# Attention inside a transformer layer: score tiles in two rings of three banks, narrow products side by side, maxima turned on VectorE

## The chip, the cores and the metric

One core of a Trainium2 chip runs the whole layer in one launch. The metric is the device time in microseconds (us). Three runs of the kernel before gave 2074.88, 2077.77 and 2079.16 us. The profiled execution, from which every row below comes, took 2075.48 us, of which 2073.7 us lie between its first and last instruction.

## The reference

Four sequences of 1024 tokens, width 512, 16 heads of 32. The layer is a gated cross-attention and a gated feed-forward part:

```
x = x + tanh(g_xattn) * attention(layernorm(x), ctx, ctx)
x = x + tanh(g_ffn)   * ffn(layernorm(x))

scores = einsum('bhsd,bhtd->bhst', qh, kh) / sqrt(32)
attn   = softmax(scores, axis=-1)
out    = einsum('bhst,bhtd->bhsd', attn, vh)
```

The feed-forward part (512 to 2048 and back) rounds its values to a grid and is not touched here. The softmax needs, for each query, the maximum of its scores over all 1024 keys, the exponentials, and their sum.

## The kernel before, in words

The kernel has three parts in time: projections of q, k and v (`project_pass`), attention (`attend_pass`, which shares its block with the projections, so that they overlap), then the output projection and the feed-forward part.

**Units of the attention.** A *half* is 512 queries of four heads of one sequence: 8 halves per sequence, 32 in all. A half takes 8 *steps*, one per 128 keys, so there are 256 steps (`BSTEPS` is 64 per sequence). Every score is computed twice. First in tiles of 128 queries x 512 keys for the maximum (`scores_for_max`, line 189, 32 tiles per half): VectorE reduces each tile to its row maxima (`maxima`, line 200). This runs 10 steps ahead (a half of 32 tiles and `AHEAD` = 8 tiles). The 16 columns of negated maxima of a half (`mneg`, line 204) are then turned by a TensorE transpose (line 194), split by VectorE into a high and a low part (`m_hi`, `m_lo`, lines 210 and 212), and SyncE copies the two into rows 96 and 97 of the stacked q tile by DMA (`put_rows`, line 175). There the second computation of the scores, 128 keys x 512 queries (`scores`, line 770), takes them in as two more contraction rows, against ones in k. ScalarE exponentiates the result (line 696) into `probs`, a ring of four steps. TensorE multiplies v by the exponentials (`weigh_v`, line 786, four heads, each with 32 output rows), and multiplies ones by the sum of two steps' exponentials (`weigh_ones`, line 811, four heads of 32 rows, half the queries per step), after GpSimd has added the two steps (line 660). In a step TensorE issues four max tiles, four score tiles, four narrow products of v and four narrow products of ones; in fp32 each narrow product stands as two instructions in the records.

**The end of a half.** ScalarE copies the numerator (line 702) and the denominator (line 706) out of PSUM; VectorE inverts the denominator in eight pieces of 64 columns, one per step (line 732); GpSimd multiplies (line 665); SyncE stores (line 619).

**Order.** Every engine's order is written by hand (`step` in each block), waits are semaphores. TensorE's order in a step is: two score tiles, max tile, two score tiles, max tile, four products of v, max tile, four products of ones, max tile (lines 816 to 837). In one step of each half the transpose takes a place. The max tiles alternate between two banks (line 189, `n % 2`), so a tile waits until the one two before it has been reduced (line 188). The score tiles lie in two pairs of banks, each pair read by one exponential of 1024 columns. Batches run in a hardware loop on each engine: three passes of the loop (lines 841, 750, 718, 683, 646), and the last batch written out.

**The projections** use four banks in turn for their products (`PBANKS`), 12 tiles per chunk of 512 tokens, 8 chunks, and in the last three chunks max tiles of the first half and a quarter are put between them (`MAX_AFTER`). The first half's maxima are turned after product tile 4 of the last chunk and split after tile 5 (`TURN_AFTER`). SyncE's queue holds, in order: copying the rows of half 0, loading q and k of head group 1, the last stores, loading v of group 1 and q, k, v of group 2, copying the rows of half 1, loading group 3 (lines 635 to 645).

Of the kernel before, what the change touches and what calls it, by code (L numbers as in the profile page):

```python
# [95 lines left out]
QK_LOADS = 3 * (SB + 1)  # L96

# [6 lines left out]
class Lead:  # L104
# [4 lines left out]
    def __init__(self, nc, ctx, q_hi, q_lo, k_hi, k_lo, v_in):  # L109
# [9 lines left out]
        self.m_hi = m.sb("m_hi", [GH * QT, P], F32R)  # L119
        self.m_lo = m.sb("m_lo", [GH * QT, P], F32R)  # L120
        self.sm_ps = [m.ps(f"sm{i}") for i in range(2)]
# [8 lines left out]
        self.mT_done = m.sem("mT_done")  # L130
        self.m_hi_done = m.sem("m_hi_done")
        self.m_lo_done = m.sem("m_lo_done")
        self.rows_in = m.sem("rows_in")
# [7 lines left out]
        self.inv_done = m.sem("inv_done")  # L141
        self.o_done = m.sem("o_done")
# [28 lines left out]
    def put_rows(self, sp, b, h):  # L171
        g, half = place(h)
        sp.wait_ge(self.m_lo_done, HALVES * b + h + 1)
        for r, src in ((0, self.m_hi), (1, self.m_lo)):
            sp.dma_start(words(self.qs[g][STACK + r:STACK + r + 1, half]), words(src[:])).then_inc(self.rows_in, DMA)

    def scores_for_max(self, pe, b, n):
        nc = self.nc
        h, i = divmod(n, MTILES)
        g, half = place(h)  # L180
        j, r = divmod(i, QT * SB)
        st, th = divmod(r, SB)
# [6 lines left out]
        nc.tensor.matmul(self.sm_ps[n % 2][:], self.qs[g][0:STACK, half, j, st * P:(st + 1) * P],  # L189
                         self.ks[g][0:STACK, j, th * NT:(th + 1) * NT], start=True, stop=True).then_inc(self.sm_done, 1)  # L190

    def turn_maxima(self, pe, b, h):
        pe.wait_ge(self.mneg_done, HALVES * b + h + 1)
        self.nc.tensor.transpose(self.sm_ps[1][0:GH * QT, 0:P], self.mneg[:], self.ident[:]).then_inc(self.mT_done, 1)

    def maxima(self, dve, b, n):
# [3 lines left out]
        nc.vector.tensor_reduce(self.mx2[h % 2][:, i // SB, i % SB:i % SB + 1], self.sm_ps[n % 2][:],  # L200
# [5 lines left out]
    def split_maxima(self, dve, b, h):  # L206
        nc = self.nc
        n = HALVES * b + h + 1
        dve.wait_ge(self.mT_done, n)
# [9 lines left out]
PBANKS = 4  # L219
# [4 lines left out]
             PNCH - 1: (1, 1, 1, 1, 0, 1, 1, 1, 1, 1, 1, 2)}  # L224
TURN_AFTER = 4
# [10 lines left out]
def project_pass(nc, lead, block, x, ctxT, wqT, wkT, wvT, bq, bk, bv, q_hi, q_lo, k_hi, k_lo, v_out):  # L236
# [6 lines left out]
    with ExitStack() as ctx:  # L243
# [139 lines left out]
        def _(act):  # L383
# [32 lines left out]
            act.sem_inc(lead.exp_done, 2)  # L416
            act.sem_inc(lead.o_read, 1)
            act.sem_inc(lead.den_read, 1)
# [12 lines left out]
        def _(dve):  # L431
# [42 lines left out]
            def maxima(c, n):  # L474
                if isinstance(c, int):
                    if c == NCH - 1 and n == TURN_AFTER + 1:
                        lead.split_maxima(dve, 0, 0)
                    for tile in max_tiles(c, n):
                        lead.maxima(dve, 0, tile)

# [36 lines left out]
        def _(pe):  # L517
            def tile(c, n, products):
# [4 lines left out]
                if isinstance(c, int):  # L523
                    if c == NCH - 1 and n == TURN_AFTER:
                        lead.turn_maxima(pe, 0, 0)
# [32 lines left out]
            pe.sem_inc(lead.pv_done, PS)  # L558
            pe.sem_inc(lead.ones_done, 2)
# [9 lines left out]
def attend_pass(nc, lead, block, inputs_read, store_rest, oT):  # L569
    with ExitStack() as ctx:  # L570
# [10 lines left out]
        den = [m.sb(f"den{i}", [P, NT]) for i in range(2)]  # L581
        o_fin = [m.sb(f"o_fin{i}", [P, NT]) for i in range(2)]
        st_ps = [ctx.enter_context(nc.psum_tensor(f"att_st{i}", [P, 2, NT], F32)) for i in range(2)]
# [14 lines left out]
        inv_done = lead.inv_done  # L598
        o_done = lead.o_done
# [16 lines left out]
        def _(sp):  # L616
# [29 lines left out]
            with sp.Fori(0, BATCH - 1) as b:  # L646
                batch(b, True)
            batch(BATCH - 1, False)
            sp.wait_ge(rows_in, 2 * DMA * HALVES * BATCH)
# [4 lines left out]
        def _(pool):  # L654
            def add_pair(b, q):

                pool.wait_ge(ones_done, PAIRS * b + q + 1)
                pool.wait_ge(exp_done, 2 * BSTEPS * b + 4 * q + 6)
# [3 lines left out]
            def normalise(b, h):  # L662
                pool.wait_ge(o_stored[h % 2], DMA * (GROUPS * b + h // 2 + 1))
                pool.wait_ge(inv_done, HALVES * b + h + 1)
# [18 lines left out]
            with pool.Fori(0, BATCH - 1) as b:  # L683
                batch(b)
            batch(BATCH - 1)

        @block.scalar
        def _(act):
            def exps(b, s):
                for p in range(2):  # L690
                    act.wait_ge(st_done, 2 * BSTEPS * b + 2 * s + p + 1)
                    if p == 0:
# [3 lines left out]
                    nc.scalar.activation(probs[:, s % PS, 2 * p:2 * p + 2], st_ps[p][:], ACT.Exp,  # L696
# [7 lines left out]
            def read_denominator(b, h):  # L704
                act.wait_ge(ones_done, PAIRS * b + KT // 2 * (h + 1) + 2)
                nc.scalar.copy(den[h % 2][:], den_ps[:]).then_inc(den_read, 1)  # L706

            def step(b, s):
# [4 lines left out]
                if s >= KT and s % KT == ONES_LAG - 1:  # L713
                    read_denominator(b, s // KT - 1)
# [3 lines left out]
            with act.Fori(0, BATCH - 1) as b:  # L718
                for s in range(4, BSTEPS + 4):
                    step(b, s)  # L720
            for s in range(4, BSTEPS + 4):
                step(BATCH - 1, s)

        @block.vector
        def _(dve):
            E8 = NT // KT

            def invert(b, h, e):

                if e == 0:  # L730
                    dve.wait_ge(den_read, HALVES * b + h + 2)
                ins = nc.vector.reciprocal(den[h % 2][:, e * E8:(e + 1) * E8], den[h % 2][:, e * E8:(e + 1) * E8])  # L732
                if e == KT - 1:
                    ins.then_inc(inv_done, 1)

            BEFORE = KT + ONES_LAG
            def step(b, s):
                turn = s % KT == KT - 2 and exists(b, s // KT + 1, HALVES)
                for k in range(PER):
                    if k == 1 and turn:  # L740
                        lead.split_maxima(dve, b, s // KT + 1)
                    if k == turn and s >= BEFORE:
                        invert(b, (s - BEFORE) // KT, (s - BEFORE) % KT)
                    n = MTILES + AHEAD + PER * s + k
                    if exists(b, n, BTILES):
                        lead.maxima(dve, b, n)

            for s in range(BEFORE):
                step(0, s)
            with dve.Fori(0, BATCH - 1) as b:  # L750
                for s in range(BEFORE, BSTEPS + BEFORE):
                    step(b, s)
            for s in range(BEFORE, BSTEPS + BEFORE):
                step(BATCH - 1, s)

        @block.tensor
        def _(pe):
            def scores(b, s, p):
# [3 lines left out]
                if isinstance(b, int) and b == 0 and s < BSTEPS and s % (SB * KT) == 0 and p == 0:  # L762
                    pe.wait_ge(rows_set, 2 + g)
                if isinstance(b, int) and b == 0 and s == 0 and p == 1:
                    pe.wait_ge(pj_free, over - 2)
                if kt == 0 and p == 0:
                    pe.wait_ge(rows_in, 2 * DMA * (HALVES * b + h + 1))
                pe.wait_ge(exp_done, 2 * BSTEPS * b + 2 * s + p + 1)
                for j in (2 * p, 2 * p + 1):
# [862 lines left out]
```

## Time and profile before

| part of the profiled execution | us |
|---|---|
| device time of the execution | 2075.48 |
| span, first to last instruction | 2073.7 |
| projections, until the first score tile | 0 to 303.61 |
| attention, until TensorE's last product of it | 303.61 to 1300.13 |
| gap on TensorE before the next part | 1300.13 to 1317.00 |
| output projection and feed-forward | 1317.00 to 2073.7 |

Over the span TensorE (PE) is busy 1986.0 us (96%), VectorE (DVE) 1559.7 us (75%), ScalarE (ACT) 1059.5 us (51%), GpSimd (POOL) 976.0 us (47%). A busy share is an average over parts with different limits, and matmul ends are modelled, so what one matmul costs is best read from the distance between the starts of two.

### The profile page before, as it was taken

What the parts mean: (1) busy time and instruction counts of PE and PEld (TensorE: products, weight loads), DVE (VectorE), ACT (ScalarE), POOL (GpSimd) and SP (SyncE); (2) the same over time, 40 slices, a digit from 0 to 9 for tenths busy, and PEclk for the clock granted to TensorE, in tenths of its full rate; (3) what the DMA queues carried; (4) which work ended last, traced back from release to release, by engine and by line L of the source; (5) the groups of instructions that cost most, each with busy time, mean ns of one, the idle gap of its engine ahead of it and who ended that gap; (6) DMA issues with size and microseconds to landing.
All of it is one profiled execution on the core that took longest, in us unless ns stands there. A gap on an engine that the chain in (4) does not pass through costs nothing. (4 is left out here: it accounts for less than half of the span.)

```text
span 2073.7 us, 31961 instructions
## 1 busy us (share of the span) xinstructions
PE 1986.0 (96%) x10594; PEld 1251.4 (60%) x10594; DVE 1559.7 (75%) x2595; ACT 1059.5 (51%) x1398; POOL 976.0 (47%) x405
## 2 busy tenths in 40 slices
PE   7999999999999999999999999687899999999997
PEld 6888874444444444444444444465688888888886
DVE  6455657787767787777877875587779888888876
ACT  3232225555545555455555556355656556557554
POOL 1000007566656666566666667587234334334332
PEclk9999999999999999999999999899899999999999
DMA  6749367033303333123333000797101101101110
GB/s 248 262 163 317 139 200 157 7 83 83 78 24 66 83 83 80 37 56 78 83 82 78 12 12 12 237 339 270 67 1 62 61 0 61 61 3 57 62 41 22
DMA packets 117718, 200.20 MB, mean 97 GB/s; under 512 B 7632, under 2 KB 41424, under 8 KB 117584
## 3 DMA queue, kind: packets, MB, share of 16 engines
q1 hardware_dynamic: 117584, 198.48, 33.2%
q8 instruction: 76, 1.25, 0.3%
q14 instruction: 58, 0.48, 0.1%
HBM read 122.43 MB, written 75.50 MB: 95 GB/s over the span
## 5 line engine op out<-in xcount | busy, mean ns | idle before, releaser
L200 DVE TENSOR_REDUCE att_mx<-att_sm 128x1 f32<-128x512 f32 x1024 | 670.9, 675 | 206.4 <-PE att_sm L189 206.1
L660 POOL TENSOR_TENSOR att_psum<-att_probs 128x2048 f32<-128x2048 f32 x127 | 582.2, 4584 | 404.4 <-PE att_den L811 351.5
L696 ACT ACTIVATE att_probs<-att_st 128x1024 f32<-128x1024 f32 x512 | 497.4, 1022 | 428.0 <-PE att_st L770 367.2
L189 PE MATMUL att_sm<-att_ks,att_qs 96*128 96x512 f32 x1024 | 453.0, 449 | 5.7 <-DVE att_mx L200 5.4
L1375 POOL TENSOR_TENSOR ffn_a<-ffn_a,ffn_v 128x512 f32<-128x512 f32 x128 | 219.9, 1718 | 385.0 <-DVE ffn_v L1396 385.0
L189 PEld LDWEIGHTS att_sm<-att_ks,att_qs 96*128 96x128 f32 x1024 | 190.0, 188 | 343.1 <-DVE att_mx L200 221.1
L770 PE MATMUL att_st<-att_qs,att_ks 98*128 98x512 f32 x1024 | 324.5, 400 | 6.8 <-issue 4.5
L786 PE MATMUL att_o<-att_probs,att_vg 128*32 128x512 f32 x2048 | 276.6, 612 | 0.1
L770 PEld LDWEIGHTS att_st<-att_qs,att_ks 98*128 98x128 f32 x1024 | 194.8, 191 | 45.0 <-issue 11.0
L1318 ACT ACTIVATE ffn_g<-ffn_v,ffn_lower_bias 128x512 f32<-128x512 f32 x128 | 93.1, 728 | 233.9 <-DVE ffn_v L1396 233.9
L1529 PE MATMUL ffn_h<-ffn_x_hi,wf_hi 128*128 128x512 f32 x512 | 205.2, 401 | 4.3 <-DVE ffn_x_lo L1450 4.3
L1545 PE MATMUL ffn_acc<-wf_lo,ffn_y 128*128 128x512 f32 x512 | 203.1, 397 | 0.0
L1545 PE MATMUL ffn_acc<-wf_hi,ffn_y 128*128 128x512 f32 x512 | 202.4, 395 | 0.0
L1529 PE MATMUL ffn_h<-ffn_x_lo,wf_hi 128*128 128x512 f32 x512 | 202.3, 395 | 0.0
L1529 PE MATMUL ffn_h<-ffn_x_hi,wf_lo 128*128 128x512 f32 x512 | 201.7, 394 | 0.0
L811 PE MATMUL att_den<-att_psum,att_ones 128*32 128x256 f32 x2032 | 162.4, 392 | 0.0
L732 DVE RECIPROCAL att_den<-att_den 128x64 f32<-128x64 f32 x256 | 136.2, 538 | 27.3 <-ACT att_den L706 22.3
L1406 DVE TENSOR_TENSOR ffn_g<-ffn_g 128x512 f32<-128x512 f32 x128 | 104.9, 819 | 64.7 <-ACT ffn_g L1319 64.7
L378 POOL TENSOR_TENSOR prj_rstd<-prj_mv,prj_eps_half 128x4 f32<-128x4 f32 x8 | 1.6, 201 | 246.4 <-DVE prj_mv L454 246.4
L1529 PEld LDWEIGHTS ffn_h<-ffn_x_hi,wf_hi 128*128 128x128 f32 x512 | 97.2, 190 | 27.0 <-DVE ffn_x_lo L1450 4.4
L1529 PEld LDWEIGHTS ffn_h<-ffn_x_lo,wf_hi 128*128 128x128 f32 x512 | 96.7, 189 | 24.9
L1529 PEld LDWEIGHTS ffn_h<-ffn_x_hi,wf_lo 128*128 128x128 f32 x512 | 96.7, 189 | 22.6
(135 smaller groups left out, 2699.2 us busy)
## 6 DMA issues: line engine op xcount, KB each, us to landing
att_qs<-q_hi SPq DMA_DIRECT2D x64, 256.0 KB, 9.9
att_ks<-k_hi SPq DMA_DIRECT2D x32, 512.0 KB, 9.8
prj_ct<-in_ctxT SPq DMA_DIRECT2D x8, 1024.0 KB, 9.6
prj_xt<-in_x SPq DMA_DIRECT2D x8, 1024.0 KB, 11.8
k_hi<-prj_kh SPq DMA_DIRECT2D x8, 1024.0 KB, 5.0
k_lo<-prj_kl SPq DMA_DIRECT2D x8, 1024.0 KB, 7.1
v<-prj_vt SPq DMA_DIRECT2D x8, 1024.0 KB, 4.4
att_qs<-q_lo SPq DMA_DIRECT2D x32, 256.0 KB, 8.3
```

Source lines behind the costliest of these rows:

```text
L189: nc.tensor.matmul(self.sm_ps[n % 2][:], self.qs[g][0:STACK, half, j, st * P:(st + 1) * P], self.ks[g][0:STACK, j, th * NT:(th + 1) * NT], ...
L200: nc.vector.tensor_reduce(self.mx2[h % 2][:, i // SB, i % SB:i % SB + 1], self.sm_ps[n % 2][:], AX_X, ALU.max).then_inc(self.sm_read, 1)
L660: nc.gpsimd.tensor_tensor(psum[q % 2][:], probs[:, slot], probs[:, slot + 1], ALU.add).then_inc(sum_done, 1)
L696: nc.scalar.activation(probs[:, s % PS, 2 * p:2 * p + 2], st_ps[p][:], ACT.Exp, scale=SCALE).then_inc(exp_done, 1)
L732: ins = nc.vector.reciprocal(den[h % 2][:, e * E8:(e + 1) * E8], den[h % 2][:, e * E8:(e + 1) * E8])
L770: mm = nc.tensor.matmul(st_ps[p][:, j % 2], ks[g][0:MROWS, j, kt * P:(kt + 1) * P], qs[g][0:MROWS, half, j], start=True, stop=True)
L786: mm = nc.tensor.matmul(o_ps[j * DH:(j + 1) * DH], vg[g][:, kt, j * DH:(j + 1) * DH], probs[:, s % PS, j], start=(kt == 0), stop=(kt == KT ...
L811: mm = nc.tensor.matmul(den_ps[j * DH:(j + 1) * DH, cols], ones[:], psum[q % 2][:, j, cols], start=first and part == 0, stop=last and part ...
L1375: nc.gpsimd.tensor_tensor(a[:, b], a[:, b], v[:, b], ALU.subtract).then_inc(f_done, 1)
L1406: nc.vector.tensor_tensor(g1[:, b], g1[:, b], g0[:, b], ALU.subtract).then_inc(d_done, 1)
L1529: mm = nc.tensor.matmul(h_ps[s % HB][:], lhsT, rhs, start=(j == 0), stop=(j == len(products) - 1))
L1545: mm = nc.tensor.matmul(acc[t][:], lhsT, rhs, start=(f == 0 and j == 0), stop=(f == KF - 1 and j == len(products) - 1))
```

## The change

- The max tiles lie in a ring of three banks, the score tiles in another ring of three banks, each tile in a bank of its own; both rings start anew with each half (`i % RING`, `back(i)` gives the distance to the last use of the bank). The projections keep three banks of four.
- TensorE's order in a step: max tile, score tile, four times over, then the four products of v, then the four products of ones.
- ScalarE takes four exponentials of 512 columns per step in place of two of 1024.
- The maxima are split where they stand, one query per partition, and turned by a VectorE transpose in blocks of 32x32; SyncE copies them with four DMAs in place of two. The TensorE transpose is gone. The turning follows directly on the last maximum.
- The denominator is read from PSUM by a VectorE transpose (in place of ScalarE's copy), inverted in 16 columns, and spread back by a second transpose (in place of eight reciprocals of 64 columns).
- The loops over batches are written out on all engines.
- In the last projection chunk one max tile follows each product tile.

```diff
+RING = 3
+SCORES = GH * KT
+def back(i):
+    return RING if i >= RING else i + 1 + (SCORES - 1 - i) % RING
...
-        sp.wait_ge(self.m_lo_done, HALVES * b + h + 1)
-        for r, src in ((0, self.m_hi), (1, self.m_lo)):
-            sp.dma_start(words(self.qs[g][STACK + r:STACK + r + 1, half]), words(src[:])).then_inc(self.rows_in, DMA)
+        sp.wait_ge(self.m_turned, HALVES * b + h + 1)
+        for w in range(P // DH):
+            sp.dma_start(words(self.qs[g][STACK:MROWS, half]).rearrange("r j (s u) -> r (j s) u", u=P)[:, :, w * DH:(w + 1) * DH],
+                         self.m_rows[w * DH:(w + 1) * DH]).then_inc(self.rows_in, DMA)
...
-        if i == 1 and not (isinstance(b, int) and HALVES * b + h == 0):
-            pe.wait_ge(self.m_lo_done, HALVES * b + h)
-        if not (isinstance(b, int) and BTILES * b + n < 2):
-            pe.wait_ge(self.sm_read, BTILES * b + n - 1)
+        if not (isinstance(b, int) and BTILES * b + n < RING):
+            pe.wait_ge(self.sm_read, BTILES * b + n - back(i) + 1)
...
-        nc.vector.tensor_copy(self.m_hi[:], self.sm_ps[1][0:GH * QT, 0:P]).then_inc(self.m_hi_done, 1)
+        nc.vector.tensor_copy(self.m_parts[:, 0], self.mneg[:]).then_inc(self.m_hi_done, 1)
         dve.wait_ge(self.m_hi_done, n)
-        nc.vector.tensor_tensor(self.m_lo[:], self.sm_ps[1][0:GH * QT, 0:P], self.m_hi[:].bitcast(F32),
-                                ALU.subtract).then_inc(self.m_lo_done, 1)
+        nc.vector.tensor_tensor(self.m_parts[:, 1], self.mneg[:], words(self.m_parts[:, 0]), ALU.subtract).then_inc(self.m_lo_done, 1)
+        dve.wait_ge(self.m_lo_done, n)
+        if not (isinstance(b, int) and HALVES * b + h == 0):
+            dve.wait_ge(self.rows_in, P // DH * DMA * (n - 1))
+        nc.vector.transpose(self.m_rows[:], words(self.m_parts[:]).rearrange("p r c -> p (r c)")).then_inc(self.m_turned, 1)
...
-PBANKS = 4
+PBANKS = 3
-             PNCH - 1: (1, 1, 1, 1, 0, 1, 1, 1, 1, 1, 1, 2)}
-TURN_AFTER = 4
+             PNCH - 1: (1, 1, 1, 1, 1, 1, 1, 1, 1, 1, 1, 1)}
...
+                for j in range(GH):
+                    act.wait_ge(st_done, GH * (BSTEPS * b + s) + j + 1)
+                    if j == 0:
                         act.wait_ge(pv_done, BSTEPS * b + s + 1)
                         act.wait_ge(sum_done, PAIRS * b + s // 2 + 1)
+                    nc.scalar.activation(probs[:, s % PS, j], st_ps[(GH * s + j) % SCORES % RING][:], ACT.Exp,
+                                         scale=SCALE).then_inc(exp_done, 1)
...
+            def spread(b, h):
+                dve.wait_ge(ones_done, PAIRS * b + KT // 2 * (h + 1) + 2)
+                dve.wait_ge(o_done, HALVES * b + h + 1)
+                nc.vector.transpose(den[h % 2][:], den_ps[:]).then_inc(den_read, 1)
+            def invert(b, h):
+                dve.wait_ge(den_read, HALVES * b + h + 2)
+                dve.wait_ge(inv_done, HALVES * b + h)
+                nc.vector.reciprocal(inv[:], den[h % 2][:].rearrange("p (c w) -> p c w", w=DH)[:, :, 0:1]).then_inc(inv_short, 1)
+            def gather(b, h):
+                dve.wait_ge(inv_short, HALVES * b + h + 1)
+                nc.vector.transpose(den[h % 2][:].rearrange("p (c w) -> p c w", w=DH),
+                                    inv[:].broadcast_to([P, NT // DH, DH])).then_inc(inv_done, 1)
+            DIVIDE = {(0, 0): spread, (0, 2): invert, (1, 2): gather}
...
+                for j in range(GH):
+                    for n in tiles[j:j + 1]:
+                        lead.scores_for_max(pe, b, n)
+                    if exists(b, s, BSTEPS):
+                        scores(b, s, j)
                 if s >= 1 and exists(b, s - 1, BSTEPS):
                     weigh_v(b, s - 1)
-                for n in tiles[1:3] if turn else tiles[2:3]:
-                    lead.scores_for_max(pe, b, n)
                 if s >= ONES_LAG:
                     weigh_ones(b, (s - ONES_LAG) // 2, s % 2)
-                for n in tiles[3:4]:
-                    lead.scores_for_max(pe, b, n)
...
-            with pe.Fori(0, BATCH - 1) as b:
+            for b in range(BATCH):
                 for s in range(ONES_LAG, BSTEPS + ONES_LAG):
                     step(b, s)
```

The same is done to the loops of the other four engines.

## Rows read from the trace of the kernel before

**Rows 1.** Busy time of each engine (with instructions), clock, DMA share, by stretch
```profile
303.61:335.93 32.32, 28.27 (x154) 12.76 (x153) 24.14 (x38) 16.28 (x17) 19.35 (x5) 1.00 0.96 242
335.93:1274.00 938.07, 929.56 (x5765) 419.93 (x5766) 731.93 (x1280) 498.00 (x538) 590.17 (x151) 0.99 0.28 60
```
**Rows 2.** Groups of instructions, 340 to 1290 us: busy, mean ns, idle before
```profile
L200 DVE TENSOR_REDUCE att_mx<-att_sm 128x1 f32<-128x512 f32 x950 | 621.4, 675 | 197.2 <-PE att_sm L189 197.0
L660 POOL TENSOR_TENSOR att_psum<-att_probs 128x2048 f32<-128x2048 f32 x122 | 559.3, 4584 | 350.0 <-PE att_den L811 347.7 <-ACT att_probs L696 2.3
L696 ACT ACTIVATE att_probs<-att_st 128x1024 f32<-128x1024 f32 x489 | 474.8, 1022 | 409.8 <-PE att_st L770 349.0 <-POOL att_psum L660 60.4
```
**Rows 3.** Timeline (start us, us, what), TensorE in one step, and two reductions of VectorE
```profile
807.17 0.63 PE L770 MATMUL att_st<-att_qs,att_ks 98*128 98x512 f32 x2
...
807.88 0.63 PE L770 MATMUL att_st<-att_qs,att_ks 98*128 98x512 f32 x2
...
808.44 1.22 DVE L200 TENSOR_REDUCE att_mx<-att_sm 128x1 f32<-128x512 f32 x2
...
808.67 1.07 PE L786 MATMUL att_o<-att_probs,att_vg 128*32 128x512 f32 x8
809.67 0.50 PE L189 MATMUL att_sm<-att_ks,att_qs 96*128 96x512 f32 x1
810.09 0.64 PE L811 MATMUL att_den<-att_psum,att_ones 128*32 128x256 f32 x8
810.66 0.50 PE L189 MATMUL att_sm<-att_ks,att_qs 96*128 96x512 f32 x1
811.00 0.39 PE L770 MATMUL att_st<-att_qs,att_ks 98*128 98x512 f32 x1
```
**Rows 4.** Timeline of TensorE, one of the last ten steps, without max tiles
```profile
1288.62 1.20 PE L770 MATMUL att_st<-att_qs,att_ks 98*128 98x512 f32 x4
1289.74 1.06 PE L786 MATMUL att_o<-att_probs,att_vg 128*32 128x512 f32 x8
...
1291.17 0.50 PE L770 MATMUL att_st<-att_qs,att_ks 98*128 98x512 f32 x1
```
**Rows 5.** Timeline of TensorE, starts of the score tiles around a turned half
```profile
799.36 0.64 PE L770 MATMUL att_st<-att_qs,att_ks 98*128 98x512 f32 x2
...
803.35 0.63 PE L770 MATMUL att_st<-att_qs,att_ks 98*128 98x512 f32 x2
```
**Rows 6.** TensorE's waits: us in total, times, longest
```profile
PE att_sm L189 <- DVE att_mx L200: 5.4, 4, 2.0
PE att_st L770 <- issue: 4.5, 2, 2.3
```
**Rows 7.** By stretch as in rows 1, around the two loop ends
```profile
560.00:620.00 60.00, 55.67 (x329) 24.53 (x329) 42.42 (x75) 27.61 (x30) 34.46 (x9) 0.94 0.18 40
820.00:880.00 60.00, 55.90 (x323) 24.70 (x322) 41.61 (x74) 27.89 (x31) 32.21 (x9) 0.91 0.16 38
```
**Rows 8.** Timeline, turning of the first two halves and what waits for it
```profile
279.70 0.19 DVE L204 TENSOR_REDUCE att_mneg<-att_mx 128x16 f32<-128x32 f32 x1
...
285.64 0.62 SPq L175 DMA_DIRECT2D att_qs<-att_m_hi  x1
...
335.93 0.73 PE L770 MATMUL att_st<-att_qs,att_ks 98*128 98x512 f32 x2 [2.29 <-DMA att_qs<-att_m_lo]
```
**Rows 9.** Row copies (L175, att_m_lo) between 400 and 1250 us, 27 of them
```profile
DMA to landing us min/median/max: 1.8/1.9/3.6
```
**Rows 10.** Timeline, end of the attention
```profile
1300.20 0.59 ACT L706 COPY att_den<-att_den 128x512 f32<-128x512 f32 x1 [1.99 <-PE att_den L799]
1300.82 3.43 DVE L732 RECIPROCAL att_den<-att_den 128x64 f32<-128x64 f32 x8 [10.56 <-ACT att_den L706]
```
**Rows 11.** Timeline, product tile 3 of the first chunk and VectorE freeing tiles
```profile
22.61 0.39 PE L521 MATMUL prj_pj<-prj_c_hi,prj_w_hi 128*128 128x512 f32 x1
...
23.94 2.07 DVE L471 SCALAR_TENSOR_TENSOR prj_kl<-prj_pj,prj_bqk,prj_kh 128x512 fp32r<-128x512 f32 x3
```

More of the change, by code:

```diff
@@ L475, in maxima @@
                 if isinstance(c, int):
-                    if c == NCH - 1 and n == TURN_AFTER + 1:
-                        lead.split_maxima(dve, 0, 0)
                     for tile in max_tiles(c, n):
                         lead.maxima(dve, 0, tile)
+                        if tile == MTILES - 1:
+                            lead.turn_maxima(dve, 0, 0)
             def chunk(i, par, more):
@@ L581, in attend_pass @@
         den = [m.sb(f"den{i}", [P, NT]) for i in range(2)]
+        inv = m.sb("inv", [P, NT // DH, 1])
         o_fin = [m.sb(f"o_fin{i}", [P, NT]) for i in range(2)]
-        st_ps = [ctx.enter_context(nc.psum_tensor(f"att_st{i}", [P, 2, NT], F32)) for i in range(2)]
+        st_ps = [m.ps(f"st{i}") for i in range(RING)]
         o_ps = m.ps("o")
@@ L598, in attend_pass @@
         inv_done = lead.inv_done
+        inv_short = lead.inv_short
         o_done = lead.o_done
@@ L645, in _ @@
             lead.put_rows(sp, 0, 2)
[L646 to L649, printed above, removed]
+            for b in range(BATCH):
+                batch(b, b < BATCH - 1)
+            sp.wait_ge(rows_in, P // DH * DMA * HALVES * BATCH)
             for i in range(2):
@@ L682, in _ @@
                     pool.wait_ge(rows_set, q + 1)
-            with pool.Fori(0, BATCH - 1) as b:
+            for b in range(BATCH):
                 batch(b)
-            batch(BATCH - 1)
         @block.scalar
@@ L746, in step, with scores @@
                         lead.maxima(dve, b, n)
+                        if n % MTILES == MTILES - 1:
+                            lead.turn_maxima(dve, b, n // MTILES)
             for s in range(BEFORE):
                 step(0, s)
-            with dve.Fori(0, BATCH - 1) as b:
+            for b in range(BATCH):
                 for s in range(BEFORE, BSTEPS + BEFORE):
                     step(b, s)
-            for s in range(BEFORE, BSTEPS + BEFORE):
-                step(BATCH - 1, s)
         @block.tensor
         def _(pe):
-            def scores(b, s, p):
+            def scores(b, s, j):
                 h, kt = divmod(s, KT)
                 g, half = place(h)
-                if isinstance(b, int) and b == 0 and s < BSTEPS and s % (SB * KT) == 0 and p == 0:
+                i = GH * kt + j
+                first = isinstance(b, int) and b == 0
+                if first and s < BSTEPS and s % (SB * KT) == 0 and j == 0:
                     pe.wait_ge(rows_set, 2 + g)
-                if isinstance(b, int) and b == 0 and s == 0 and p == 1:
+                if first and s == 0 and j == 2:
                     pe.wait_ge(pj_free, over - 2)
[L766 to L769, printed above, removed]
-                    mm = nc.tensor.matmul(st_ps[p][:, j % 2], ks[g][0:MROWS, j, kt * P:(kt + 1) * P],
-                                          qs[g][0:MROWS, half, j], start=True, stop=True)
-                mm.then_inc(st_done, 1)
+                if i == 0:
+                    pe.wait_ge(rows_in, P // DH * DMA * (HALVES * b + h + 1))
+                if not (first and GH * s + j < RING):
+                    pe.wait_ge(exp_done, GH * (BSTEPS * b + s) + j - back(i) + 1)
+                nc.tensor.matmul(st_ps[i % RING][:], ks[g][0:MROWS, j, kt * P:(kt + 1) * P],
+                                 qs[g][0:MROWS, half, j], start=True, stop=True).then_inc(st_done, 1)
             def weigh_v(b, s):
```

70 lines of the change are left out of this document (17 added, 53 removed).

## The prediction

> **What bounds the kernel now.** I read the table of stretches first. From 335.93 to 1274 us, the attention behind its first eight steps, TensorE is busy 929.6 of 938.1 us at a clock of 0.99, VectorE 731.9, GpSimd 590.2, ScalarE 498.0 [rows 1]. Then the groups with their idle time: VectorE's reductions, GpSimd's additions and ScalarE's exponentials each stand idle ahead of their work, waiting for TensorE (197.0, 347.7 and 349.0 us) [rows 2], while TensorE waits for VectorE 5.4 us in all and for "issue" 4.5 us [rows 6]. So TensorE's own sequence sets the time. As matmul ends are modelled, I read it from starts in the timeline: the two neighbouring score-tile rows at 807.17 and 811.00 are one step, 3.83 us [rows 3].
>
> The step's parts, from the starts in [rows 3]. Wide after wide: 807.17 to 807.88 is 0.71 us for three wide matmuls, 0.237 each. Wide to narrow: 807.88 to 808.67 is 0.79 for three wide, 0.08 over 0.71 (call it D). The four v products and what it takes to come back to a wide tile: 808.67 to 809.67, 1.00. The four ones products of half the columns: 810.09 to 810.66, 0.57. The difference, 0.43 us for 256 columns, doubles to 0.86 for 512; so each narrow group holds about 0.14 us beside its columns (E). The first wide after a narrow group, to a wide: 810.66 to 811.00, 0.34, 0.10 over 0.237 (U). Sum from 807.17: 0.71 + 0.79 + 1.00 + 0.42 + 0.57 + 0.34 = 3.83. The reader is to see that the step loses nothing to a wait, but time to going from wide to narrow and back twice in a step.
>
> **TensorE's new step.** All eight wide come first, v and ones follow one another. The last ten steps of before, which have no max tiles, already have v and ones side by side: four score tiles 1288.62 to 1289.74, 1.12 us, then v and ones 1289.74 to 1291.17, 1.43 us [rows 4]. That is 0.86 + 0.43 + 0.14: one E, nothing between the two. Four more wide at 0.237 on top: 1.12 + 0.95 + 1.43 = 3.50 us. A D, an E and a U are gone, 0.33 us per step. Steps 8 to 245 have max tiles: 238 x 0.33 = 78.5 us saved. If v and ones side by side were to cost the whole E after all, it would be 238 x 0.19 = 45; I take 3.50, as the rows show it.
>
> **Do the readers keep up?** In the new step, with the first max tile at 0, wide tiles start at 0, 0.34, 0.58 and so on; the fourth max tile at about 1.53, the fourth score tile at 1.76. In a ring of three the fourth needs the bank of the first. A reduction starts some 0.5 us behind its tile's start and takes 0.675 [rows 2]: free at 1.2; two in a row take 1.22, 0.61 each [rows 3]. The first exponential starts at 0.8; 1024 columns take 1.022 [rows 2] and a copy of 512 takes 0.59 [rows 10], so I take 0.59 for 512: free at 1.4. Both are in time, by about 0.3 us. In all, ScalarE has 4 x 0.59 = 2.4 us per step (2.0 before), VectorE 4 x 0.61 = 2.4, both of 3.50, GpSimd 4.58 of the 7.0 us of two steps. Cost nothing; without that cover, rival B.
>
> **The turning of the maxima.** The TensorE transpose goes: a step with it lasts 803.35 - 799.36 = 3.99 [rows 5], 0.16 over 3.83, times 30 = 4.8 saved. On VectorE the last maximum is now followed by four small dependent operations (negated maxima, high, low, turn). The 128x16 one takes 0.19 [rows 8]; with their waits I estimate 0.25 each. In the same step the second denominator transpose (one reduction's length, below) stands ahead of the last two reductions. So VectorE, which would be done at 0.54 + 4 x 0.61 + 0.07 = 3.05 us, is free at 3.05 + 0.61 + 4 x 0.25 = 4.6, and the next step's first reduction (due at 3.50 + 0.54) starts 0.5 late; the fourth max tile waits some 0.25 us. Bounds 0 to 0.9. 30 x 0.25 = 7.5 us added.
>
> **The denominator.** No row shows a VectorE transpose. The nearest of the same tile: a reduction of 128x512 from PSUM, 0.675 us [rows 2]; the far end: eight reciprocals over 512 columns, 3.43 us [rows 10]. I take 0.68, the row that it is nearest to in form. At the Trainium skill's rate (Vector Engine (DVE) Microarchitecture Reference, "The reshape front-end and per-opcode configuration": the 32x32 transpose is pipelined to one element per cycle and lane) it would be much the same; no row here shows it. The first transpose stands ahead of a step's first reduction; the denominator is ready as the step before ends, so it runs from 0.1 to 0.8, and the reduction ends at 1.5, where the fourth max tile is due at 1.53: just in time, 0 added (bounds 0 to 3 us per half). Reciprocals leave VectorE; as it waited for TensorE, that frees nothing. At the very end, though, they are on the path: copy 0.59 and 3.43 [rows 10] become two transposes and a short inversion, 1.7: 2.3 saved.
>
> **SyncE and the rows.** Rows are turned about 1.1 us into the seventh step of the half before. Four issues at 0.62 [rows 8] and 1.9 to landing [rows 9] make 4.4; the score tiles that wait for them come 6.2 us later. Covered, by 1.8 us. Ahead of them in SyncE's queue stands the store of a half two earlier, whose product GpSimd finishes just before; behind them the loads of q and k, which wait for nothing new.
>
> **The loops.** Two loop ends cost TensorE 4.5 us on its own and 3.9 at VectorE's (2.0 and 1.9 of the 5.4) [rows 6], 8.4 together; the third pass runs into the written-out batch without one. Behind each the granted clock drops to its lower level: 60 x 0.06 + 60 x 0.09 = 9.0 us lost [rows 7]. Written out, both go: 17.4 us. The other way it could cost: code of four batches is fetched where a loop's code was; the first pass and the last batch already run through without such a wait [rows 6]. Bounds 0 and 17.4; I take 17.4.
>
> **The first eight steps.** Step 8 starts at 335.93, held by the DMA of half 1's rows [rows 8], in a stretch with DMA 0.96 busy [rows 1]. Faster steps gain nothing there: TensorE is ready at about 330 and waits longer. But half 0 is now turned on its last maximum, at 280 and not ahead of 285.64 [rows 8], and the loads behind it start some 4 us earlier. I let rows 1 land, and step 8 start, 3.4 us earlier (bounds 0 and 6).
>
> **The last ten steps** have no max tiles, so the fourth score tile meets the ring: first exponential 0.54 to 1.13, fourth tile at 1.18 and not at 0.81: 0.39 x 10 = 3.9 added. **Three product banks:** tile 3 of the first chunk started at 22.61, but VectorE frees tile 0 only at 23.94 + 0.7 [rows 11]: 2.1 us added; with a drop of the clock behind it 3.8. The later chunks' nearest tile has over a microsecond of slack by the same comparison.
>
> **The sum.** -78.5 - 4.8 + 7.5 - 17.4 - 3.4 + 3.9 - 2.3 + 2.1 = -92.9 us, from the profiled execution's 2075.48: 1982.6. The median of the runs shown lies 2.3 above that execution, so 1985.
>
> **Rivals.**
> B, the readers' rings hold TensorE. Every wide matmul now waits for a reader, with 0.3 us of slack at the fourth; ScalarE takes four instructions for two. For: two engines of three already at 0.7 of the step. Against: all were idle waiting for TensorE [rows 2]. If their latency is 0.4 to 0.5 longer than I read, each step loses 0.1 to 0.2: 24 to 48 us, 2009 to 2033. By the Trainium skill (TensorE: Matmul & The Clock Gate, "A second HAM failure mode: psum-queue depth-cycling") short idles between groups that cycle through PSUM banks let the clock fall again and again; in the rows the clock falls only by stalls of about 2 us [rows 7].
> C, the rows come late (slower than before). Four scattered DMAs behind one another; one copy took up to 3.6 to land [rows 9]. From 1.8 us of extra time on, TensorE stalls at each half. For the whole gain to go it takes 93 / 31 = 3.0 us per half, of which the lower clock is some 1.3 to 1.7 as at the loop ends; so rows that are 3.5 us later than I have them. At 5 us late: 3.2 + 1.5, 31 times, 2130. A transpose that costs as much as the reciprocals, 3.4 us, does the same: 2.5 us of stall twice a half, some 2140.
> D, it doesn't do what it says: v and ones side by side keep their E (45 in place of 78.5) and the written-out code waits for its fetch where the loop did: 2035.
> E, the turn and the tail cost nothing and the rows of half 1 come 6 us earlier: 1971 or less.
>
> **Chances.** Forecast 0.60 (its own range 1972 to 2003), B 0.19, D 0.06, C 0.05, E 0.10. For 8 in 10 I leave out most of C, D and the lower part of E: 1969 to 2022. A change of 0.2%, 4 us, is about what a measurement can tell from none. Faster 0.94, the same 0.01, slower 0.05.
>
> **What would show it.** Starts of the first max tile of neighbouring steps 3.50 us apart, the clock at 1.00 in all of the attention behind its start, no waits of 2 us near 570, 606, 823 and 860, VectorE's transposes near 0.68 and exponentials near 0.59. TensorE waits on the reductions about 0.25 once per half; a wait on rows once, before step 8. A step of 3.6 or more, or a wait on the row DMAs in most halves, would make the prediction wrong.

## The result, and the profile after

The changed kernel takes 2162.57 us (median of 4 runs, 2160.94 to 2164.43) where the kernel before takes 2076.44 (4 runs, 2074.88 to 2079.16): 1.0414 times as long, 95% interval 1.0396 to 1.0432. Forecast were 1985, so it is 178 us over the forecast and slower than before.

TensorE's new order did what it was to do. The timeline of TensorE in the changed kernel (start us, us, what) for one step and the first tiles of the next two:

```profile
1002.91 0.50 PE L200 MATMUL att_sm<-att_ks,att_qs 96*128 96x512 f32 x1
1003.25 0.39 PE L776 MATMUL att_st<-att_qs,att_ks 98*128 98x512 f32 x1
...
1004.65 0.40 PE L776 MATMUL att_st<-att_qs,att_ks 98*128 98x512 f32 x1
1004.99 1.07 PE L790 MATMUL att_o<-att_probs,att_vg 128*32 128x512 f32 x8
1005.87 0.61 PE L815 MATMUL att_den<-att_psum,att_ones 128*32 128x256 f32 x8
1006.41 0.50 PE L200 MATMUL att_sm<-att_ks,att_qs 96*128 96x512 f32 x1
...
1007.69 0.40 PE L776 MATMUL att_st<-att_qs,att_ks 98*128 98x512 f32 x1
1012.23 0.50 PE L200 MATMUL att_sm<-att_ks,att_qs 96*128 96x512 f32 x1 [4.14 <-DVE att_mx L207]
```

From 1002.91 to 1006.41 the step is 3.50 us, where it was 3.83 [rows 3]. The next one does not end: its fourth max tile waits 4.14 us for VectorE. TensorE's waits (us in total, times, longest) say how often, next to [rows 6]:

```profile
PE att_sm L200 <- DVE att_mx L207: 121.4, 30, 4.2
...
PE att_st L776 <- DMA att_qs<-att_m_rows: 4.9, 2, 2.9
```

Once per half. The reductions named as the releaser are as fast as before (0.678 us against 0.675 in [rows 2]), so I looked at what VectorE did between them. Timeline of VectorE and of GpSimd over the same stretch of the changed kernel:

```profile
1006.56 0.18 DVE L211 TENSOR_REDUCE att_mneg<-att_mx 128x16 f32<-128x32 f32 x1
1006.78 4.37 DVE L218 CAST att_m_parts<-att_mneg 128x16 fp32r<-128x16 f32 x1
1011.18 0.17 DVE L220 TENSOR_TENSOR att_m_parts<-att_mneg,att_m_parts 128x16 fp32r<-128x16 f32 x1
1011.39 0.21 DVE L224 STREAM_TRANSPOSE att_m_rows<-att_m_parts 128x32 f32<-128x32 f32 x1
1011.53 2.44 DVE L207 TENSOR_REDUCE att_mx<-att_sm 128x1 f32<-128x512 f32 x4
```
```profile
1004.06 1.29 POOL L674 TENSOR_TENSOR att_o_fin<-att_o_raw,att_den 128x512 f32<-128x512 f32 x1
1006.60 4.52 POOL L668 TENSOR_TENSOR att_psum<-att_probs 128x2048 f32<-128x2048 f32 x1 [1.24 <-PE att_den L815]
```

A copy of 16 columns takes 4.37 us. It is recorded as busy time, not as a wait; and it ends, at 1011.15, just behind the end of GpSimd's addition of 2048 columns at 1011.12. In the projections, where GpSimd does not add, the same line's fastest copy takes 174 ns (tile view of the changed kernel; ns least/median/most):

```profile
L218 DVE CAST att_m_parts<-att_mneg x32: 174/4368/4416, 281.8 to 1348.0; 128x16 fp32r<-128x16 f32 x32
```

Then the clock. The stretch that answers to the second of [rows 1]:

```profile
335.97:1356.68 1020.71, 896.90 (x5751) 450.11 (x5751) 774.58 (x1161) 517.06 (x990) 594.06 (x152) 0.94 0.26 55
```

TensorE idles 124 of 1021 us, and the granted clock is 0.94 where it was 0.99: behind nearly every one of the 4.1 us stalls it falls to its lower level. From one step's first score tile to the next one's, a step with a turn lasts 9.5 us (median) and not 3.99 [rows 5]: 3.5 of work, 4.15 of stall, the rest the work done at the lower clock. Thirty of these are what turns a gain into a loss.

### The profile page after: what moved, and what is told of

Same layout as the page of the kernel before. It is cut to its first block and busy times, and to the rows that moved or that the text cites. A ratio compares the mean times of both kernels' runs of the same rounds, so it can differ in the third digit from the quotient of the medians.

```text
span 2158.7 us, 29370 instructions
## 1 busy us (share of the span) xinstructions
PE 1955.3 (91%) x10562; PEld 1283.1 (59%) x10562; DVE 1596.5 (74%) x2467; ACT 1076.6 (50%) x1878; POOL 973.7 (45%) x405
## 5 line engine op out<-in xcount | busy, mean ns | idle before, releaser
L207 DVE TENSOR_REDUCE att_mx<-att_sm 128x1 f32<-128x512 f32 x1024 | 637.8, 678 | 227.0 <-PE att_sm L200 226.9
L704 ACT ACTIVATE att_probs<-att_st 128x512 f32<-128x512 f32 x1024 | 533.1, 602 | 511.5 <-PE att_st L776 511.5
L200 PE MATMUL att_sm<-att_ks,att_qs 96*128 96x512 f32 x1024 | 444.0, 435 | 121.4 <-DVE att_mx L207 121.4
L776 PE MATMUL att_st<-att_qs,att_ks 98*128 98x512 f32 x1024 | 409.5, 403 | 7.1 <-DMA att_qs<-att_m_rows 4.9
L200 PEld LDWEIGHTS att_sm<-att_ks,att_qs 96*128 96x128 f32 x1024 | 196.4, 192 | 289.5 <-DVE att_mx L207 218.9
L790 PE MATMUL att_o<-att_probs,att_vg 128*32 128x512 f32 x2048 | 300.2, 661 | 0.0
L815 PEld LDWEIGHTS att_den<-att_psum,att_ones 128*32 128x32 f32 x2032 | 70.2, 118 | 173.7 <-issue 173.5
L815 PE MATMUL att_den<-att_psum,att_ones 128*32 128x256 f32 x2032 | 169.1, 408 | 0.0
L218 DVE CAST att_m_parts<-att_mneg 128x16 fp32r<-128x16 f32 x32 | 131.4, 4107 | 1.1
```

The source lines that it names most:

```text
L200: nc.tensor.matmul(self.sm_ps[i % RING][:], self.qs[g][0:STACK, half, j, st * P:(st + 1) * P], self.ks[g][0:STACK, j, th * NT:(th + 1) * N ...
L218: nc.vector.tensor_copy(self.m_parts[:, 0], self.mneg[:]).then_inc(self.m_hi_done, 1)
L704: nc.scalar.activation(probs[:, s % PS, j], st_ps[(GH * s + j) % SCORES % RING][:], ACT.Exp, scale=SCALE).then_inc(exp_done, 1)
L776: nc.tensor.matmul(st_ps[i % RING][:], ks[g][0:MROWS, j, kt * P:(kt + 1) * P], qs[g][0:MROWS, half, j], start=True, stop=True).then_inc(st ...
L790: mm = nc.tensor.matmul(o_ps[j * DH:(j + 1) * DH], vg[g][:, kt, j * DH:(j + 1) * DH], probs[:, s % PS, j], start=(kt == 0), stop=(kt == KT ...
L815: mm = nc.tensor.matmul(den_ps[j * DH:(j + 1) * DH, cols], ones[:], psum[q % 2][:, j, cols], start=first and part == 0, stop=last and part ...
```

## The experiments

Nine kernels ran. The first theory (T1) was that the copy waits for GpSimd's addition to end. The rivals: that writing the rounded form from SBUF is slow in itself (T2), that any small VectorE operation on SBUF waits (T3).

**One line other: the copy becomes a reduction** (e1_reduce).

```diff
-        nc.vector.tensor_copy(self.m_parts[:, 0], self.mneg[:]).then_inc(self.m_hi_done, 1)
+        nc.vector.tensor_reduce(self.m_parts[:, 0], self.mx2[h % 2][:], AX_X, ALU.max, negate=True).then_inc(self.m_hi_done, 1)
```

> The changed kernel with one line other: the high part of the maxima is written by a second reduction of the same 128x32 tile, in place of a copy of the 128x16 result. Theory T1 (a VectorE copy from SBUF to SBUF waits while GpSimd's addition runs, 4.4 us; other forms do not): the 4.37 us go to about 0.2, TensorE's 4.15 us waits and the clock drops behind them go, the turned step falls from 9.5 to about 3.75 us, and the time from 2162.6 by 30 x 5.75 to about 1990. T2 (writing the fp32r conversion from SBUF is slow in any form) or T3 (any small VectorE operation on SBUF waits for GpSimd): 4.4 us and 2160 stay.

It takes 2161.78 us, 1.0402 times the kernel before (1.0376 to 1.0427): nothing gained. But the timeline of VectorE moved the wait by one line:

```profile
1007.62 0.19 DVE L211 TENSOR_REDUCE att_mneg<-att_mx 128x16 f32<-128x32 f32 x1
1007.84 0.19 DVE L218 TENSOR_REDUCE att_m_parts<-att_mx 128x16 fp32r<-128x32 f32 x1
1008.06 4.14 DVE L220 TENSOR_TENSOR att_m_parts<-att_mneg,att_m_parts 128x16 fp32r<-128x16 f32 x1
```

The addition of GpSimd began at 1007.63 and took 4.53 us there. So the reduction from and to SBUF, with the same rounding, runs under the addition in 0.19 us: T2 and T3 fall. And T1 as I had it falls too: it is not the copy alone. A subtraction of two tiles that both lie in SBUF waits as well. In the kernel before, the split read the maxima from PSUM (lines 210 and 212), one operand at most from SBUF. There the copy (line 210) took 0.27 us and the subtraction (line 212) 0.28 in each of the 32 halves, in 31 of them with over 2 us of the addition left: with an input in PSUM neither was held.

**Half the addition** (e2_half_add).

```diff
-                nc.gpsimd.tensor_tensor(psum[q % 2][:], probs[:, slot], probs[:, slot + 1], ALU.add).then_inc(sum_done, 1)
+                nc.gpsimd.tensor_tensor(psum[q % 2][:, 0:2], probs[:, slot, 0:2], probs[:, slot + 1, 0:2], ALU.add).then_inc(sum_done, 1)
...
-                    mm = nc.tensor.matmul(den_ps[j * DH:(j + 1) * DH, cols], ones[:], psum[q % 2][:, j, cols],
+                    mm = nc.tensor.matmul(den_ps[j * DH:(j + 1) * DH, cols], ones[:], psum[q % 2][:, j % 2, cols],
```

> The changed kernel with GpSimd adding 1024 of the 2048 columns (heads 2 and 3 take the sums of 0 and 1, so the denominators are not the reference's); the copy stays. T1: the copy ends when the shorter addition ends, some 2.3 us less 0.2, so 2.1 us in place of 4.37; TensorE's wait falls to about 1.9 us, time about 2162 - 30 x 2.3 = 2095 or less. T2: the copy stays at 4.37 us and the time at 2160.

The copy follows the length of GpSimd's instruction. VectorE's and GpSimd's timelines of this kernel:

```profile
1022.24 0.19 DVE L211 TENSOR_REDUCE att_mneg<-att_mx 128x16 f32<-128x32 f32 x1
1022.46 2.22 DVE L218 CAST att_m_parts<-att_mneg 128x16 fp32r<-128x16 f32 x1
```
```profile
1022.28 2.37 POOL L668 TENSOR_TENSOR att_psum<-att_probs 128x1024 f32<-128x1024 f32 x1 [3.46 <-PE att_den L815]
```

The addition ends at 1024.65, the copy at 1024.68. The time is 2084.0 (one run), against 2095 or less forecast by T1.

**Four forms under the addition** (e3_probe, on the base of e1_reduce). Four operations of 16 columns on constants in SBUF, one in each of four steps of a half (`r` is the step), put in ahead of the step's second reduction.

```diff
+                if r == 0:
+                    forms = lambda: nc.vector.tensor_copy(dst[:, 0], src)
+                elif r == 2:
+                    forms = lambda: nc.vector.tensor_tensor(dst[:, 1], src, other, ALU.subtract)
+                elif r == 6:
+                    forms = lambda: nc.vector.tensor_scalar(dst[:, 2], src, 2.0, 1.0, ALU.mult, ALU.add)
+                elif r == 3:
+                    forms = lambda: nc.vector.tensor_copy(dst[:, 3], src)
...
+                forms().then_inc(lead.probed, 1)
```

> The kernel with the second reduction, and four extra 128x16 operations of VectorE on constants in SBUF in each half, ahead of the second reduction of a step, some 1.2 to 1.8 us into it: a copy in step 0 of a half and a tensor_scalar in step 6 (GpSimd's addition runs then, until about 4.7 us), a subtraction of two SBUF tiles in step 2 (the addition runs too), a copy in step 3 (GpSimd idle). T1: the copy of step 0 and the tensor_scalar take about 3 us, the subtraction and the copy of step 3 about 0.17. T3: all three under the addition take 3 us. T2 (conversion to fp32r): all four about 0.17, since none converts.

The tile view of the probe (ns least/median/most):

```profile
L752 DVE TENSOR_SCALAR att_probe<-att_ones x32: 132/165/2977, 365.2 to 1615.0; 128x16 f32<-128x16 f32 x32
L748 DVE COPY att_probe<-att_ones x32: 174/3628/3646, 373.7 to 1615.1; 128x16 f32<-128x16 f32 x32
L750 DVE TENSOR_TENSOR att_probe<-att_ones x32: 176/3645/3658, 384.5 to 1615.4; 128x16 f32<-128x16 f32 x32
L754 DVE COPY att_probe<-att_ones x32: 156/158/4597, 390.5 to 1616.6; 128x16 f32<-128x16 f32 x32
```

Neither of the two plain copies rounds to another form, and they take 3.63 us or 0.16: where the addition had 3.60 us left at the start of the copy, 3.63; where GpSimd was idle, 0.16. The copy of step 3 met GpSimd idle 31 times of 32; the one time that it met an addition, with 4.57 us left, it took 4.60. The subtraction with two SBUF inputs took 3.65 with 3.6 left, which my expectation had at 0.17. The question of tensor_scalar is left almost open: in this kernel GpSimd was idle at 31 of the 32; the one under an addition, with 2.95 us left, took 2.98, which suggests that it waits too. This kernel takes 2388 us (one run): a held copy and a held subtraction more in each half.

From here on the theory is T1b: a copy from SBUF to SBUF and an operation with two SBUF inputs both wait out the addition. Its rival is T4: some small operation at this place always waits, whatever its form.

**The harm alone** (e6_before_cast). The kernel before, with one such copy and nothing of the change.

```diff
         dve.wait_ge(self.mT_done, n)
...
+        nc.vector.tensor_copy(self.m_parts[:], self.mneg[:]).then_inc(self.cast_done, 1)
         nc.vector.tensor_copy(self.m_hi[:], self.sm_ps[1][0:GH * QT, 0:P]).then_inc(self.m_hi_done, 1)
```

> The kernel before, and nothing of the change, with one copy of the 128x16 negated maxima from SBUF to SBUF added on VectorE ahead of the split, once per half. There the addition of GpSimd has some 2.9 us left when the split is made. T1b: the copy takes 2.8 us in place of 0.17, TensorE stalls 1 to 2 us at the max tiles in each half and the clock drops behind some of these: 2075 + 31 x (1 to 3.5), 2105 to 2180. T4 or a cause in the new order of TensorE: at most 31 x 0.2 = 6 us more than before.

2224.02 us, 1.0716 times the kernel before (1.0699 to 1.0732). Its tile view, and the first of TensorE's waits in the attention:

```profile
L214 DVE CAST att_m_parts<-att_mneg x32: 165/2871/2976, 285.0 to 1407.3; 128x16 fp32r<-128x16 f32 x32
```
```profile
PE att_sm L191 <- DVE att_m_lo L217: 79.8, 30, 2.7
```

So 2.87 us of one VectorE instruction, once per half, cost 147 us, 4.6 per half, with none of the new order in the kernel. It is more than I gave it, 30 to 105. I had put TensorE's wait at 1 to 2 us per half, and it is 2.7; and the granted clock is 0.93 from 340 to 1400 us, where the kernel before has 0.99 from 340 to 1290. By these, 79.8 us are waits and 0.06 x 1060 = 64 the lower clock, 144 together. The steps that held the copy lasted 6.6 to 7.9 us and the ones behind them, without a wait of their own, mostly 5.4 to 6.6, in place of 3.99 and 3.83.

**The cause taken away** (e7_reductions). The split made of reductions alone: negated maximum, its rounded form, the rounded maximum (which is the negative of that), and the sum over the pair for the low part.

```diff
-            nc.vector.tensor_reduce(self.mneg[:], self.mx2[h % 2][:], AX_X, ALU.max, negate=True).then_inc(self.mneg_done, 1)
+            nc.vector.tensor_reduce(self.pair[:, :, 0], self.mx2[h % 2][:], AX_X, ALU.max, negate=True).then_inc(self.mneg_done, 1)
...
+        nc.vector.tensor_reduce(self.m_parts[:, 0], self.mx2[h % 2][:], AX_X, ALU.max, negate=True).then_inc(self.m_hi_done, 1)
+        nc.vector.tensor_reduce(self.pair[:, :, 1].bitcast(F32R), self.mx2[h % 2][:], AX_X, ALU.max).then_inc(self.m_hi_done, 1)
...
-        nc.vector.tensor_copy(self.m_parts[:, 0], self.mneg[:]).then_inc(self.m_hi_done, 1)
...
-        nc.vector.tensor_tensor(self.m_parts[:, 1], self.mneg[:], words(self.m_parts[:, 0]), ALU.subtract).then_inc(self.m_lo_done, 1)
...
+            nc.vector.tensor_reduce(self.m_parts[:, 1], self.pair[:], AX_X, ALU.add).then_inc(self.m_lo_done, 1)
```

> The changed kernel with the maxima split by reductions alone: negated maximum, its rounded value, the rounded maximum (its negative), and a reduction over the pair for the low part; no copy and no operation with two SBUF inputs is left under GpSimd's addition. T1b (a copy SBUF to SBUF and an operation with two SBUF inputs both wait out the addition; reductions, reciprocals and transposes do not): no VectorE operation of the split over 0.25 us, TensorE's 4.1 us waits gone, the turned step at 3.5 to 4.0 us, the clock at its upper level in all of the attention but its start, about 2162.6 - 30 x 5.75 = 1990 us (1980 to 2000). T4 (some small operation at this place always waits, whichever its form): the wait moves to the next operation and 2160 stays, as it did with one line changed.

1988.35 us (5 runs, 1986.51 to 1989.46), 0.9576 times the kernel before (0.9563 to 0.9589). T4 falls. This version beats both kernels. Its groups of instructions on VectorE from 340 to 1180 us (busy, mean ns), and its stretch, after [rows 1]:

```profile
L207 DVE TENSOR_REDUCE att_mx<-att_sm 128x1 f32<-128x512 f32 x945 | 586.9, 678 | 169.4 <-PE att_sm L200 169.4
L731 DVE STREAM_TRANSPOSE att_den<-att_den 128x512 f32<-128x512 f32 x30 | 21.5, 717 | 18.4 <-PE att_den L817 18.4
L740 DVE STREAM_TRANSPOSE att_den<-att_inv 128x512 f32<-128x512 f32 x30 | 21.0, 701 | 0.0
L736 DVE RECIPROCAL att_inv<-att_den 128x16 f32<-128x16 f32 x30 | 7.0, 233 | 0.0
...
L222 DVE TENSOR_REDUCE att_m_parts<-att_pair 128x16 fp32r<-128x32 f32 x30 | 5.6, 187 | 3.3
```
```profile
335.00:1180.00 845.00, 843.96 (x5720) 437.12 (x5722) 649.07 (x1191) 514.15 (x986) 590.68 (x151) 1.00 0.30 66
```

TensorE is busy 843.96 of 845.00 us at clock 1.00. Between e7_reductions and the changed kernel lie 174 us and one thing: which forms and operands the tiny operations of the split have.

**What the rest of the change is worth.** Three kernels on that base, each with one part undone, and one on the base of e1_reduce.

Narrow products apart (e4_apart on e1_reduce, e8_apart on e7_reductions), one max tile and one score tile between them:

```diff
-                for j in range(GH):
+                for j in range(GH - 1):
...
                 if s >= 1 and exists(b, s - 1, BSTEPS):
                     weigh_v(b, s - 1)
+                for n in tiles[3:4]:
+                    lead.scores_for_max(pe, b, n)
+                if exists(b, s, BSTEPS):
+                    scores(b, s, GH - 1)
                 if s >= ONES_LAG:
```

> The kernel with the second reduction, with the last max tile and the last score tile put between the products of v and those of ones, so that TensorE goes from wide to narrow twice in a step; same work, same rings. If the 0.33 us per step comes from going to and fro between wide and narrow: steps of 3.83 us, 246 x 0.33 = 81 us over the run with the second reduction alone (about 2070). If it came from the third bank alone: no difference.

> The kernel split by reductions alone, with the last max tile and the last score tile between the products of v and those of ones, so that TensorE goes from wide to narrow and back twice in a step. If going to and fro costs the 0.33 us per step: steps of 3.83, 1988 + 246 x 0.33 = 2069. If the order costs nothing and the step came from the rings: 1988.

e4_apart takes 2220.22 us (1.0696, 1.0678 to 1.0714) against e1_reduce's 2161.78; e8_apart 2052.95 (0.99, 0.9877 to 0.9923) against e7_reductions' 1988.35. TensorE's timeline in e8_apart:

```profile
799.24 0.50 PE L200 MATMUL att_sm<-att_ks,att_qs 96*128 96x512 f32 x1
...
799.81 0.40 PE L200 MATMUL att_sm<-att_ks,att_qs 96*128 96x512 f32 x1
...
800.83 1.06 PE L792 MATMUL att_o<-att_probs,att_vg 128*32 128x512 f32 x8
801.83 0.50 PE L200 MATMUL att_sm<-att_ks,att_qs 96*128 96x512 f32 x1
802.16 0.39 PE L778 MATMUL att_st<-att_qs,att_ks 98*128 98x512 f32 x1
802.48 0.64 PE L817 MATMUL att_den<-att_psum,att_ones 128*32 128x256 f32 x8
803.05 0.50 PE L200 MATMUL att_sm<-att_ks,att_qs 96*128 96x512 f32 x1
```

1.00 from v to the next wide tile and 0.57 from ones, as in [rows 3], and steps of 3.81 us (799.24 to 803.05) in place of 3.50. The total grows by 65 and not by 81: with a pause in the middle of its wide tiles TensorE has no late reader in the turned step (3.81 there too, against 3.79 in e7_reductions, and so 0.3 less lost per half), and the ring of score tiles costs the last ten steps less (2.89 each against 3.04). In e4_apart the normal steps are 3.81 to 3.84.

Two banks (e10_ring2).

```diff
-RING = 3
+RING = 2
```

> The kernel split by reductions alone, in the new order, but both rings with two banks in place of three. If the new order needs the third bank: the third max tile waits for the first's reduction (free at 1.23 us of the step), the fourth for the second's (1.84), the fourth score tile for the second exponential (1.95), so it starts at about 2.2 in place of 1.76: 0.4 us per step, 1988 + 100 = 2085. If the readers are quick enough with two: 1988.

2101.89 us (1.0131, 1.0114 to 1.0148), 113 over e7_reductions; steps of 3.97, in one of eight, the one with the first denominator transpose, 4.17. TensorE's timeline of an ordinary step:

```profile
805.61 0.50 PE L200 MATMUL att_sm<-att_ks,att_qs 96*128 96x512 f32 x1
...
806.42 0.40 PE L778 MATMUL att_st<-att_qs,att_ks 98*128 98x512 f32 x1
806.89 0.50 PE L200 MATMUL att_sm<-att_ks,att_qs 96*128 96x512 f32 x1
807.23 0.40 PE L778 MATMUL att_st<-att_qs,att_ks 98*128 98x512 f32 x1
807.49 0.51 PE L200 MATMUL att_sm<-att_ks,att_qs 96*128 96x512 f32 x1
807.83 0.40 PE L778 MATMUL att_st<-att_qs,att_ks 98*128 98x512 f32 x1
```

The rows show no wait, as ends are modelled, but the starts do: the third max tile comes 1.28 us into the step, the fourth 1.88 and the fourth score tile 2.22, where 1.23, 1.84 and about 2.2 were expected. TensorE's recorded waits for the reductions are 8.9 us in 31 times, one per half.

So the new order without the third bank is slower than the kernel before, by 1.3%; and three banks with the narrow products apart (e8_apart) are 22 us faster than the kernel before, of which the loops, below, are 15. Order and ring belong together.

The loops (e9_loops): the batches in hardware loops again.

```diff
-            for b in range(BATCH):
+            with pe.Fori(0, BATCH - 1) as b:
                 for s in range(ONES_LAG, BSTEPS + ONES_LAG):
                     step(b, s)
+            for s in range(ONES_LAG, BSTEPS + ONES_LAG):
+                step(BATCH - 1, s)
```

> The kernel split by reductions alone, with the batches in hardware loops again (three passes and the last batch written out). By the prediction, two loop ends on TensorE and two on VectorE of 2.0 to 2.3 us, each with a drop of the clock, come back: 17 us slower than with the loops written out. If written-out code has a cost of its own: less than that, or none.

2003.44 us (0.9648, 0.9633 to 0.9663), 15.1 over e7_reductions. Its TensorE waits, from the profiled execution of 2007.08 us, have the loop ends back (e7_reductions has no "issue" row and 1.3 us at `att_mx`):

```profile
PE att_sm L200 <- issue: 11.0, 2, 5.6
PE att_sm L200 <- DVE att_mx L207: 3.6, 3, 1.4
```

## Why the prediction was wrong, by its own steps

**The step that failed** is the turning of the maxima. It put four small dependent operations at "0.25 each" from the nearest row, the 0.19 us of the 128x16 reduction [rows 8], bounds 0 to 0.9 us per half. For the operations by themselves that is right: 0.19, 0.17, 0.17, 0.21. But that row is a reduction with one input. Its duration was carried to a copy and a subtraction whose inputs the change had moved from PSUM to SBUF, without a look at what else ran: GpSimd's addition starts as the last max tile of the half is reduced (1006.60 against 1006.56 above), so the copy meets nearly its whole length, in 30 of 32 halves. The term was +7.5 us; measured, with the clock behind it, (9.5 - 3.5) x 30 = 180. Nearly everything the forecast missed is in it: 1985 + 180 - 7.5 = 2157, against 2162.6.

The rule was to be had. The Trainium skill (VectorE: DVE Perf Modes, "Two Vector instructions with no wait between them") names a second SBUF read interface of VectorE that is shared with GpSimd, and says what reads through it: the second of two SBUF inputs, or the input of an instruction in a two-port mode; "Mode 2×_2P — use both read ports for one tensor" says that copies from SBUF, fp32 too, are of that kind. The runs here agree with it form by form: copy 3.63 us and two SBUF inputs 3.65 us under the addition; reduction 0.19 and, in 31 of 32 halves under an addition, a reciprocal 0.23: not held. The runs here show the wait last to the end of GpSimd's instruction, with 0.03 us between the two ends; whether it is this interface that is held, no run here shows by itself.

**The steps that held**, as e7_reductions shows them with the cause gone:
- the new step, 3.50 us: 3.50. What is between narrow and wide was read rightly (e8_apart: 0.31 per step).
- the turned step, 3.50 + 0.25: 3.79, read from starts; most of it stands in no recorded wait.
- the denominator's transposes, 0.68: 0.717 and 0.701. The first one costs its step 0.08 (3.58), where I had 0: 2.4 us in all.
- readers in time (rival B not met): in all of the attention TensorE's recorded waits are 1.3 us for VectorE and 2.2 us for ScalarE, the latter in the last ten steps, where it was expected, and the ordinary step is 3.50 from start to start.
- SyncE's four DMAs: no half after the second waits for its rows in e7_reductions. In the changed kernel the last half does (2.94 us), behind the late copy.
- the loops, 17.4: 15.1. That the total is near is in part luck, as its parts differ: in e9_loops TensorE's own two ends cost 11.0 us and not 4.5, and its waits for VectorE grow by 2.3 (3.6 against 1.3) and not by 3.9. The profiled execution is the slowest of its four, 19.8 us over that of e7_reductions.
- step 8 starts at 333.9 (332.5 forecast, 334.6 with the 2.1 us of the product tile that the sum adds; 335.97 in the changed kernel, where half 1 is turned 1.1 us later than in e7_reductions, with no copy held: 0.18 us at 326.30).
- the end of the attention, 2.3 saved: 1.5, as TensorE's wait before the output projection is 15.4 us where it was 16.9.
- the last ten steps, 2.94: 3.04. Tile 3 of the first chunk, 2.1: a wait of 1.8 us in the changed kernel.
- the sum, 1985: 1988.

Slips in its working, small beside the step that failed: 3.05 + 0.61 + 4 x 0.25 is 4.66, so by its own sum the next reduction is 0.6 us late and not 0.5; 1.18 - 0.81 is 0.37 and not 0.39; 23.94 + 0.7 - 22.61 is 2.0 and not 2.1. Rival C takes the lower clock behind a stall as 1.3 to 1.7 us, where the 9.0 us of [rows 7] over four stalls make 2.25; behind the 4.15 us stalls it measured some 1.85.

**The rivals.** Rival C had a stall at the right place, once per half, with the clock behind it, and a price of the right kind, 3.2 + 1.5 us in each of 31 halves and 2130 in all; but it looked for it in the row DMAs or in the large transposes. Neither was slow. None of the rivals named the small operations, and a term of 0.25 us per half seemed too small to be bounded by anything but its neighbours. A chance of 0.05 for slower was too small for a change that put three new forms of instruction on an engine in the middle of a ring.

## What to carry to other kernels

Before a VectorE operation is moved from PSUM to SBUF, or from one form to another, look in the timeline at what GpSimd does at that moment: a copy or an operation with two SBUF inputs may last until GpSimd's instruction ends, whatever its size, and the profile books that as busy time of the small one. In a group's row compare least and median: 174 against 4368 ns for one shape is a wait in disguise. Where such an operation stands between the readers of a ring, write it as a reduction, or let it read PSUM with at most one input in SBUF, or put it where GpSimd is idle; a gain of 0.33 us in each of 246 steps is lost to one stall of 4.15 us in each eighth step and to the clock that falls behind it.

## What the runs showed of the hardware that was not expected

- A 128x16 fp32 copy from SBUF to SBUF on VectorE: 0.16 us with GpSimd idle, 3.63 with 3.60 us of a GpSimd tensor_tensor left, 2.22 with 2.19 left, 4.37 with 4.34 left. A subtraction with both inputs in SBUF: 0.17 and 3.65. A reduction (0.19), a reciprocal of 16 columns (0.23) from and to SBUF under the same addition: not held. A copy of 16x128 from PSUM (0.27), and a subtraction of an SBUF tile from a PSUM tile (0.28) under it: not held. GpSimd's addition was not lengthened by a held copy (4.52 to 4.58 us with one in the changed kernel, 4.52 to 4.61 without).
- A stall of TensorE can cost nearly twice itself: in e6_before_cast one copy 2.7 us too long made TensorE wait 2.7 us and the half 4.6 us longer, the rest by the lower clock behind it (0.93 in place of 0.99).
- Four narrow fp32 products of 512 columns and four of 256 next to each other cost one overhead of about 0.14 us together, in the middle of wide ones too.
